# Layer 1 K kept once per pair of heads, score products over 64 rows

**Profile.** One profiled execution on the slowest core, in us unless ns is written; L12 is line 12 of the kernel. 1 busy time (PEld: TensorE's weight loads), 2 busy tenths in 40 slices (PEclk: granted clock), 3 DMA queues, 4 the chain that ended last, 5 costly groups with the idle time before them and its releaser, 6 DMA issues.

```text
span 346.8 us, 5322 instructions; the slowest of 8 cores (342.2 to 346.8 us)
## 1 busy us (share of the span) xinstructions
PE 310.0 (89%) x1964; PEld 252.0 (73%) x1964; DVE 215.3 (62%) x637; ACT 185.5 (53%) x387; POOL 79.9 (23%) x106
## 2 busy tenths in 40 slices
PE   1858997978698998999999999999999999989992
PEld 1856976855476554779798997798975655889992
DVE  2157246576999875655424676889999735474322
ACT  0325542546737647664276753786676667474440
POOL 6447901104363004105000101151630000000000
PEclk9989999899969999999999999999999998999997
DMA  6970000000000000000000000000000000000001
GB/s 151 316 259 23 1 3 0 0 0 3 0 0 1 2 0 2 0 2 1 3 0 2 0 2 7 15 2 0 3 0 0 3 2 22 0 2 0 3 0 44
DMA packets 3330, 7.57 MB, mean 22 GB/s; under 512 B 428, under 2 KB 2408, under 8 KB 3048
## 3 DMA queue, kind: packets, MB, share of 16 engines
q1 hardware_dynamic: 3178, 7.17, 7.0%
q10 hardware_dynamic: 126, 0.06, 0.1%
HBM read 6.48 MB, written 0.75 MB: 21 GB/s over the span
## 4 chain that ended last, share of the span: by engine, by line
PE 59%; DVE 23%; ACT 8%; POOL 3%; DMA 2%; issue 2%; SPq 1%; DVEq 0%
PE PC L993 7%; DVE MX L1357 6%; PE P L906 5%; PE P L742 5%; PE P L890 4%; ACT ET L1112 3%; PE P L681 3%; PE P L867 3%; PE P L752 3%; PE P L993 3%; DVE KZ L1341 3%; PE P L682 3%; PE P L683 3%; PE P L708 3%; PE P L780 2%; DMA XX<-in_x 2%
## 5 line engine op out<-in xcount | busy, mean ns | idle before, releaser
L1357 DVE TENSOR_REDUCE MX<-P 124x1 f32<-124x367 f32 x96 | 44.4, 530 | 2.4 <-PE P L867 2.1
L1112 ACT ACTIVATE ET<-P 124x372 f32<-124x372 f32 (+1 forms) x96 | 39.8, 496 | 6.6 <-PE P L906 5.3
L993 PE MATMUL PC<-W,G 128*124 128x128 f32 x288 | 37.4, 273 | 0.3 <-ACT G L1141 0.3
L993 PEld LDWEIGHTS PC<-W,G 128*124 128x124 f32 x288 | 35.9, 186 | 2.0 <-ACT G L1141 1.1
L1141 ACT ACTIVATE G<-PC,C 128x372 f32<-128x372 f32 x48 | 26.9, 574 | 17.3 <-PE PC L683 17.1
L906 PE MATMUL P<-Q,KZ 128*124 128x372 f32 (+1 forms) x96 | 32.5, 394 | 2.4 <-DVE Q L1368 1.3
L867 PE MATMUL P<-KZ,Q 128*124 128x372 f32 x96 | 32.3, 406 | 0.1
L607 POOL TENSOR_TENSOR smA<-smA,POWER 124x3 f32<-124x3 f32 (+1 forms) x12 | 12.2, 1021 | 83.0 <-DVE smA L1264 59.5
L641 POOL TENSOR_TENSOR smB<-smB,POWER 124x3 f32<-124x3 f32 x8 | 7.2, 897 | 97.1 <-DVE smB L1173 97.1
L1446 DVE SCALAR_TENSOR_TENSOR HC<-PC,CB,HC 124x128 f32<-124x128 f32 x72 | 20.7, 344 | 12.1 <-PE PC L993 11.7
L906 PEld LDWEIGHTS P<-Q,KZ 128*124 128x124 f32 (+1 forms) x96 | 16.5, 183 | 15.9 <-ACT ET L1112 10.1
(11 more groups left out here) (208 smaller groups left out, 702.3 us busy)
## 6 DMA issues: line engine op xcount, KB each, us to landing
WS<-in_split_w SPq DMA_DIRECT2D x1, 1536.0 KB, 15.0
W<-in_weights SPq DMA_DIRECT2D x1, 1280.0 KB, 18.2
W<-in_weights SPq DMA_DIRECT2D x1, 896.0 KB, 10.8
XX<-in_x SPq DMA_DIRECT2D x8, 95.5 KB, 4.3
FW<-in_ffw SPq DMA_DIRECT2D x1, 514.5 KB, 11.7
WS<-in_split_w SPq DMA_DIRECT2D x1, 512.0 KB, 8.1
out<-HC SPq DMA_DIRECT2D x4, 124.0 KB
W<-in_weights SPq DMA_DIRECT2D x1, 448.0 KB, 5.6
```

What stands on the lines that cost most here:

```text
L993: mm = pe.matmul(tm((e + 1) % 2, k.PC)[:, c, :], chunk(k.G1[:, (2 * e + j) % 4, :], c), w("w2", 2 * e + j), start=(j == 0), stop=(j == 1))
L1112: s.activation(l.ET[0:rows, h % ET_HEADS, k, :], l.P[0:rows, st_bank(i), 0:NT], ACT.Exp, scale=FACTOR).then_inc(l.exp1.sem, 1)
L1357: v.tensor_reduce(l.MX[:, u // CH, u % CH:u % CH + 1], l.P[0:TP, (1 + u) % 3, 0:L], AX.X, ALU.max)\
```

**Timings so far.**

- time, median of 3: 349.43 us (348.12 to 350.06)
- the profiled execution's own time: 348.63 us
- its span on the slowest core (core 3): 346.8 us
- TensorE matmuls busy: 310.0 us, 89%
- TensorE weight loads busy: 252.0 us, 73%
- VectorE (DVE) busy: 215.3 us, 62%
- ScalarE (ACT) busy: 185.5 us, 53%
- GpSimd (POOL) busy: 79.9 us, 23%
- mean granted TensorE clock, cores 0 to 7: 0.960 to 0.985 of full speed

**Task.**

```python
qkv = x @ qkv_w.T + qkv_b
qkv = qkv.reshape(b, s, h, 3, c)                 # h = 8 heads, c = 16
q, k, v = (qkv[..., 0, :], qkv[..., 1, :], qkv[..., 2, :])
scores = jnp.einsum('bshc,bthc->bhst', q, k) * factor
attn = jax.nn.softmax(scores, axis=-1)
ctx = jnp.einsum('bhst,bthc->bshc', attn, v).reshape(b, s, d)
```

**Modification.** K is kept once per pair in `KP`, [128, 4, 372], with head 2p in partitions 0 to 63 and head 2p+1 in 64 to 127. One DVE operation over 128 partitions makes a pair. Both kinds of score product read 64 partitions of both operands. The zero fill of `KZ` goes, with its count in `presets`.

```diff
@@ -226,6 +226,10 @@
     return (1 + i) % 3 if i < ST_FREE else 1 + i % 2
 
 
+def half(h):
+    return slice(64 * (h % 2), 64 * (h % 2) + 64)
+
+
 def before_in_bank(i):
     return max(j for j in range(i) if st_bank(j) == st_bank(i))
 
@@ -328,7 +332,7 @@
             l.gelu_n = sig("gelu_n", 1)
             l.hn_ready = sig("hn_ready", 2)
 
-            l.presets = sig("presets", 2)
+            l.presets = sig("presets", 1)
             l.dveB = sig("dveB", 7)
             l.n3_ready = sig("n3_ready", 2)
             l.n3T_mm = sig("n3T_mm", 2)
@@ -365,7 +369,7 @@
             l.HB = buf("HB", [TP, CH, D])
             l.NBt = buf("NBt", [TP, CH, D])
 
-            l.KZ = buf("KZ", [128, NH, NT], F32R)
+            l.KP = buf("KP", [128, 4, NT], F32R)
             l.V = buf("V", [TP, CH, NH, 32])
             l.M = buf("M", [TP, CH, NH, 64])
 
@@ -645,7 +649,6 @@
                 if n == 0:
 
                     yield "b.presets"
-                    g.memset(l.KZ[:, :, :].bitcast(F32), 0.0).then_inc(l.presets.sem, 1)
                     g.memset(l.V[:, :, :, HD + 1:32], 0.0)
                     g.memset(l.V[:, :, :, HD:HD + 1], 1.0)
                     g.memset(l.M[:, :, :, :], 0.0).then_inc(l.presets.sem, 1)
@@ -855,7 +858,7 @@
                             yield f"b.s{s}/1"
                         h, c = divmod(u, CH)
                         if u == 0:
-                            pe.wait_ge(l.presets.sem, 2)
+                            pe.wait_ge(l.presets.sem, 1)
                             pe.wait_ge(l.qk_full.sem, l.qk_full.through(n))
                         if u == 2:
                             pe.wait_ge(l.v_out.sem, l.v_out.through(n))
@@ -864,7 +867,7 @@
                         if c == 0 and h % 2 == 0:
                             pe.wait_ge(l.q_out.sem, l.q_out.at(n, h + 2))
                             pe.wait_ge(l.k_out.sem, l.k_out.at(n, h // 2 + 1))
-                        pe.matmul(l.P[0:TP, (1 + u) % 3, 0:NT], chunk(l.Q[:, h // 2, :], c), l.KZ[:, h, :],
+                        pe.matmul(l.P[0:TP, (1 + u) % 3, 0:NT], chunk(l.Q[half(h), h // 2, :], c), l.KP[half(h), h // 2, :],
                                   start=True, stop=True).then_inc(l.s1_mm.sem, 1)
 
                 yield "b.maxT"
@@ -903,7 +906,8 @@
                             pe.wait_ge(l.q2_out.sem, l.q2_out.through(n))
                         if i >= 3:
                             pe.wait_ge(l.exp1.sem, l.exp1.at(n, before_in_bank(i) + 1))
-                        pe.matmul(l.P[0:keys(k), st_bank(i), 0:NT], chunk(l.KZ[:, h, :], k, keys(k)), l.Q2[:, h // 2, :],
+                        pe.matmul(l.P[0:keys(k), st_bank(i), 0:NT], chunk(l.KP[half(h), h // 2, :], k, keys(k)),
+                                  l.Q2[half(h), h // 2, :],
                                   start=True, stop=True).then_inc(l.st_mm.sem, 1)
                     if h == AV_AFTER:
                         yield "b.av0"
@@ -1334,14 +1338,8 @@
                     yield f"b.qk{p}"
                     at = 2 * (p % 2)
                     v.wait_ge(l.qk_full.sem, l.qk_full.at(n, 2 * p + 2))
-                    if p == 0:
-                        v.wait_ge(l.presets.sem, 1)
-                    for i in range(2):
-                        r = slice(64 * i, 64 * i + 64)
-                        last = v.scalar_tensor_tensor(out=l.KZ[r, 2 * p + i, :], in0=l.QKR[r, at + 1, :],
-                                                      scalar=col("kneg")[r, :], in1=l.QKF[r, at + 1, :],
-                                                      op0=ALU.mult, op1=ALU.add)
-                    last.then_inc(l.k_out.sem, 1)
+                    v.scalar_tensor_tensor(out=l.KP[:, p, :], in0=l.QKR[:, at + 1, :], scalar=col("kneg"),
+                                           in1=l.QKF[:, at + 1, :], op0=ALU.mult, op1=ALU.add).then_inc(l.k_out.sem, 1)
 
                 yield "b.values"
                 v.wait_ge(l.v_mm.sem, l.v_mm.through(n))
@@ -1359,7 +1357,7 @@
 
                 yield "b.maxT"
                 v.wait_ge(l.s1_max.sem, l.s1_max.through(n))
-                v.wait_ge(l.presets.sem, 2)
+                v.wait_ge(l.presets.sem, 1)
                 v.tensor_scalar(l.M[:, :, :, 0], l.MX[:, :, :].rearrange("p h c -> p c h"), -1.0, None, ALU.mult)\
                     .then_inc(l.m_ready.sem, 1)
                 for p in range(4):
```

**Estimate beforehand.** DVE was taken to bound the kernel during row maxima, then TensorE during transposed products and exponentials. 349.4 - 5.1 (DVE time) + 1 (row changes) gave about 345.3 us, 8 times in 10 between 340.5 and 352.5 us.

**Outcome.** New time over old: 1.082, so slower.

The changed kernel takes 377.36 us (median of 4, 375.46 to 378.05) against 348.89 us before: a ratio of 1.082, 95% interval 1.077 to 1.087, about 28 us slower. Its profiled execution took 375.46 us, with a span of 373.7 us on core 3. DVE is busy 204.9 us, 10.4 us less than before, as intended; TensorE's matmuls are busy 339.1 us, 29.1 us more, with the same 1964 matmuls.

A forecast was written before the change was run, and what follows sets the result against it.

The forecast's parts named there:

- DVE as the limit where row maxima are made, and half of its K operations saved: Row maxima: DVE busy 20.92 of 22 and 32.58 of 35 us; 16 of 32 K operations go, 9.7 us of DVE time.
- half of the K line's share of the chain of waits: From 84 to 135 and 225 to 275 us the line has 3.4 + 6.8 = 10.2 us; half, 5.1 us, is gained.
- Their columns are unchanged, so I expect the same length: TensorE's score products over half their rows: each matmul keeps its length, so no time is added.
- a lower clock for half-filled matmuls: Rival: TensorE-bound products behind the maxima, some 33 us, partly at half speed; 12 us added, about 356 us; slower outcomes 0.20.
- The changes between 64 and 128 rows: Where score products mix with projections and expert layers, switching row counts may cost some gain: 1 us taken off.
- a small chance for the clock: Lower clock level for half-filled matmuls, the strongest way to the other side; slower by over 0.5% had 0.20.
- the 0.84 of that stretch: Granted clock from 93 to 115 us before the change, quoted as already seeing the lower level at times.

**Why the prediction was wrong.**

The forecast was 345.3 us, 4 us faster; measured were 377.36 us, 28 us slower. The main cause is that the score products read 64 rows instead of 128: with the single DVE operation kept and the products put back over all 128 rows (each then sums the scores of two heads) the kernel took 344.03 us, against 377.36 us with 64 rows. With only the rows of the products changed and K made as before it took 368.9 us, against 348.79. Most of that is time at the lower level of TensorE's clock, by an estimate 20 to 26 us; the rest goes, as far as the traces show, to waits where products over 64 and over 128 rows follow each other.

**DVE as the limit where row maxima are made, and half of its K operations saved: right, but only with full rows.** The operation over 128 partitions takes a median of 598 ns, where one over 64 took 604. The forecast took half of the K line's share of the chain of waits as the gain, 5.1 us; with the products over 128 rows the kernel gained 348.79 - 344.03 = 4.8 us, 4.4 to 6.1 by the interval. DVE's busy time fell by 10 to 12 us, so about half of it was on the path. That the sum came this near is in part luck, as the share of the chain was halved without a look at what would limit next.

**"Their columns are unchanged, so I expect the same length": this is the step that failed.** At the full clock a single product is indeed no longer (326 ns at the least before, 322 after), but the level of the clock did not stay. The forecast had named a lower clock for half-filled matmuls as its rival, with 12 us of loss, 356 us in all and a chance of 0.20 for all slower outcomes. It was the main mechanism, and sized too small: core 3 was at the lower level for 2 x (1 - 0.970) x 346.8 = 21 us before and for 2 x (1 - 0.886) x 373.7 = 85 us after. What that costs can be read from cores of the same execution: core 4, at the lower level for 41 us (clock 0.942), ended at 355.8 us, core 3 (85 us) at 373.7 and core 1 (92 us, clock 0.876) at 372.3, so 0.32 to 0.41 us for each us more. With full rows a core of the 344 us kernel had 21 us (342.4 us, clock 0.969). The 64 us more at the lower level cost an estimated 20 to 26 us. The clearest piece is one of 140 matmuls with nearly only products of layer 1's attention: 21.3 us before, 21.9 us after where the clock was granted in full, 34.2 us after where it was at the lower level. The level also stayed down in work that has few products over 64 rows: on core 3, 76 matmuls at the end of the first pair of batches, 6 of them score products, took 16.1 us instead of 8.0.

**The changes between 64 and 128 rows were in the sum with 1 us: mis-sized.** They are 84 on each core and cost 0.09 to 0.18 us each at the full clock, 0.29 us at the lower. In one piece of 200 matmuls, where score products alternate with the expert layer at a granted clock of 1.00, they took 3.9 us (29.2 to 33.1). Over the kernel the estimate for the clock leaves 5 to 11 us of the slowdown: 373.7 us of span against 342.4 us with full rows are 31 us, less 20 to 26 us. The forecast had 1 us.

The two are not independent. With a 128-row product put before each 64-row product for a maximum, for 234 changes, the kernel took 431.29 us at clocks of 0.86 to 0.89: more full-row work, but a lower clock. That the waits at the changes cause this is an inference. With the first product over 64 rows too it took 377.6 us; the first long stretch at the lower level then lasted 24 to 27 us on six of eight cores, though TensorE was busy for 24.00 of 24.00 us on the one that was read. With K's DVE operations as before and only the rows halved the kernel took 368.9 us, less than the changed kernel. DVE's saving, worth 5 us with full rows, gave nothing or cost some us with half rows. Why that is so was not tried. One reason in sight is in the second pair of batches: there 6 of 8 cores of the changed kernel had a stretch of 34 us at the lower level in its profiled execution, and only 2 of 8 a long one (20 and 24 us) in the other kernel's, and the slowest core sets the time.

**The range.** 340.5 to 352.5 us rested on a small chance for the clock. The lower level was already granted for 6.8 us in the first stretch of row maxima before the change, while DVE set the pace of the products (fifteen of them in 6.55 us); the forecast quoted the 0.84 of that stretch and should have given it more weight.

**What to carry to other kernels.**

Zero rows in a matmul operand were not wasted in this kernel, whose clock already fell at times: dropping them shortened no product at the full clock, and cost 20 us of 349 with K made as before and 33 us of 344 with the new K operation. Before narrowing a matmul's rows, look at the granted clock of the stretch and count how often narrow and full matmuls follow each other. Narrowing only some of the products need not cost less: either kind of score product alone over 64 rows, with 86 or 82 changes instead of 84, cost 20 or 25 us. The 5 us of DVE time would have to be won with products that stay over 128 rows, for instance by a cheaper way to keep the zero rows; that was not tried.

**What the runs showed of the hardware.**

- TensorE stayed longer at the lower level of its clock in work over 64 rows than in the same columns over 128, zero rows included. With only the products for the maxima over 64 rows, the first stretch of row maxima has 17 to 21 us at 1.2 GHz instead of 3 to 10, with the same columns and DVE setting the pace in both; doubling the 64-row products until TensorE had no idle record did not end it (thirty in a row in 8.7 us, without a change of form, at a granted clock of 0.50). The Trainium skill, page "TensorE: Matmul & The Clock Gate", section "What's actually happening", ties the level to how busy TensorE has been; by the profile's busy time this case does not agree (24.00 us busy of 24.00 at 0.50).
- A change between products over 64 and over 128 rows stalls: from start to start 203 instead of 28 ns behind an expert product, 260 instead of 171 ns ahead of a projection, at the lower level 600 instead of 310 ns between score products.
- Two products over different halves of the rows start together. The timeline of the changed kernel on core 4, with products of two batches on heads of different parity:

```profile
270.26 0.43 PE L909 MATMUL P<-Q,KP 64*124 64x372 f32 x1
270.26 0.43 PE L870 MATMUL P<-KP,Q 64*124 64x372 f32 x1
270.63 0.43 PE L909 MATMUL P<-Q,KP 64*124 64x372 f32 x1
```

  The starts are 3 ns apart, and the next pair follows 0.37 us later, so a pair costs about what two products over 128 rows cost in the kernel with full rows one after the other (0.17 to 0.21 us each): no gain in this kernel. The Trainium skill, page "TensorE: Matmul & The Clock Gate", section "Why this matters for your kernels", has products in different row groups run concurrently, starting within 4 ns; the trace agrees.
